# Graph layer on one core: the transposed one-hot moves from VectorE to ScalarE in four pieces, and GpSimd's gather waits move onto its index copies

## The diff under test

VectorE's one instruction for `hotT` is gone, and its third product follows the first of two additions directly. ScalarE makes `hotT` in four pieces of 512 columns, each by two activations, |place - row| and then max(0, 1 - that), with a wait on its own first result between them; the pieces stand between the weights' exponential, the one-hots `hot` and the borders. TensorE waits for a piece before each quad. On GpSimd the two empty instructions ahead of each quad's first gather are gone, the waits come ahead of an index copy, and each index copy comes ahead of the gather that it followed.

```diff
 @block.sync
-                        wait(sp, S.hotT_made, n)
+                        wait(sp, S.hotT_made, QUADS * n)
                         sp.dma_start(locrow[:, :], ...)
 @block.gpsimd
                     for u in range(steps):
                         if u % 4 == 0:
+                            pool.wait_ge(S.pv_made, QUADS * c + u // 4 + 1 - 2 * QUADS)
                             pool.wait_ge(S.idx_ready, U * c + u - 2 * U + 4)
-                            pool.nop(nofuse=True)
-
-                            pool.wait_ge(S.pv_made, QUADS * c + u // 4 + 1 - 2 * QUADS)
-                            pool.nop(nofuse=True)
-                        pool.indirect_dma_start(slot[par][:, u, :], ...)
                         if u + 8 < steps:
                             index(c, par, u + 8)
                         elif steps == U:
                             index(c + 1, 1 - par, u + 8 - U)
+                        elif u % 4 == 0:
+                            pool.nop(nofuse=True)
+                        pool.indirect_dma_start(slot[par][:, u, :], ...)
 @block.scalar
+                def turned_hots(n, q):
+
+                    four = slice(4 * q * 128, 4 * (q + 1) * 128)
+                    if q == 0:
+                        act.wait_ge(S.loc_in, 16 * n + 16)
+                    act.activation(locrow[:, four], locrow[:, four], ACT.Abs, bias=m.iota_p[0:TT, 0:1], scale=-1.0).then_inc(S.loc_far, 1)
+                    act.wait_ge(S.loc_far, QUADS * n + q + 1)
+                    wait(act, S.q_spread, QUADS * (n - 1) + q + 1)
+                    act.activation(flat(hotT[:, 4 * q:4 * q + 4, :]), locrow[:, four], ACT.Relu, bias=m.one_col[0:TT, 0:1],
+                                   scale=-1.0).then_inc(S.hotT_made, 1)
                 def body(n, par, turn):
                         act.activation(bm[:, :], bm[:, :], ACT.Exp, scale=float(HD) ** -0.5).then_inc(S.chain_act, 1)
+                    if follows:
+                        turned_hots(n + 1, 0)
+                    if exists(c):
                         hots(c, 1)
+                    if follows:
+                        turned_hots(n + 1, 1)
                     if exists(n):
                         borders(n)
+                    if follows:
+                        turned_hots(n + 1, 2)
                     if exists(c, 2):
                         hots(c, 2)
+                    if follows:
+                        turned_hots(n + 1, 3)
 @block.vector
-                def turned_hots(n):
-
-                    dve.wait_ge(S.loc_in, 16 * n + 16)
-                    wait(dve, S.q_spread, QUADS * n)
-                    dve.tensor_scalar(flat(hotT[:, :, :]), locrow[:, :], m.iota_p[0:TT, 0:1], None, ALU.is_equal).then_inc(S.hotT_made, 1)
                     if exists(c, 0):
                         add(c, 0, 0, wins)
-                    if exists(n) and exists(n + 1):
-                        turned_hots(n + 1)
+                    if exists(n, 3):
+                        product(n, par, turn, 3)
                     if exists(c, 0):
                         add(c, 0, 1, wins)
                     if exists(n, 3):
-                        product(n, par, turn, 3)
                         reduce(n, 3)
 @block.tensor
-                    if q == 0:
-                        pe.wait_ge(S.hotT_made, n + 1)
+                    pe.wait_ge(S.hotT_made, QUADS * n + q + 1)
```

More of the change, by code:

```diff
@@ L882, in gather @@
                         if u % 4 == 0:
+                            pool.wait_ge(S.pv_made, QUADS * c + u // 4 + 1 - 2 * QUADS)
                             pool.wait_ge(S.idx_ready, U * c + u - 2 * U + 4)
-                            pool.nop(nofuse=True)
-                            pool.wait_ge(S.pv_made, QUADS * c + u // 4 + 1 - 2 * QUADS)
-                            pool.nop(nofuse=True)
-                        pool.indirect_dma_start(slot[par][:, u, :], None, m.kv_d,
-                                                bass.IndirectOffsetOnAxis(ap=m.idx[:, par, u:u + 1].bitcast(U32), axis=0)).then_inc(S.arrived[par * QUADS + u // 4], 16)
                         if u + 8 < steps:
@@ L893, in gather @@
                             index(c + 1, 1 - par, u + 8 - U)
+                        elif u % 4 == 0:
+                            pool.nop(nofuse=True)
+                        pool.indirect_dma_start(slot[par][:, u, :], None, m.kv_d,
+                                                bass.IndirectOffsetOnAxis(ap=m.idx[:, par, u:u + 1].bitcast(U32), axis=0)).then_inc(S.arrived[par * QUADS + u // 4], 16)
                 for u in range(8):
@@ L941, in cleared @@
                                        m.one_col[0:TT, :].to_broadcast([TT, words]), ACT.Copy, scale=0.0).then_inc(S.agg_zero, 1)
+                def turned_hots(n, q):
[7 more added lines that the diff above has]
+                                   scale=-1.0).then_inc(S.hotT_made, 1)
                 def body(n, par, turn):
                     c, b = n - 1, n - 2
+                    follows = exists(n) and exists(n + 1)
                     if exists(b, 3):
@@ L962, in body @@
                         cleared()
+                    if follows:
+                        turned_hots(n + 1, 2)
                     if exists(c, 2):
                         hots(c, 2)
+                    if follows:
+                        turned_hots(n + 1, 3)
+                for q in range(QUADS):
+                    turned_hots(0, q)
                 act.wait_ge(S.at_const, AT_CONST)
@@ L1103, in body @@
                     if exists(n, 3):
-                        product(n, par, turn, 3)
                         reduce(n, 3)
-                turned_hots(0)
                 dve.wait_ge(S.at_const, AT_CONST)
@@ L1651 @@
 borders_made loc_in hotT_made q_spread prod_made reduced sc_turned chain chain_pe chain_act
-pv_made hot_abs hot_made summed added idx_ready at_const rescaled q_max q_first q_second q_third kpart_made agg_zero rstd_made rms_made tbl_copied flags_clear""".split()
+pv_made hot_abs hot_made summed added idx_ready at_const rescaled loc_far q_max q_first q_second q_third kpart_made agg_zero rstd_made rms_made tbl_copied flags_clear""".split()
 class Signals:
@@ L1675, in __init__ @@
          self.sc_turned, self.chain, self.chain_pe, self.chain_act, self.pv_made,
-         self.hot_abs, self.hot_made, self.summed, self.added, self.idx_ready, self.at_const, self.rescaled,
+         self.hot_abs, self.hot_made, self.summed, self.added, self.idx_ready, self.at_const, self.rescaled, self.loc_far,
          self.q_max, self.q_first, self.q_second, self.q_third, self.kpart_made, self.agg_zero, self.rstd_made, self.rms_made,
```

## The computation

```python
r, c = (edge_index[:, 0], edge_index[:, 1])      # source, target
qe = q[:, c, :]
ke = k[:, r, :]
ve = v[:, r, :]
sim = jnp.einsum('hed,hed->eh', qe, ke) * scale
m = jax.ops.segment_max(sim, c, num_segments=bs)
p = jnp.exp(sim - m[c])
s = jax.ops.segment_sum(p, c, num_segments=bs)
attn = p / s[c]
out_e = attn.T[..., None] * ve
agg = jax.ops.segment_sum(out_e, c, num_segments=bs)
```

## The kernel as it stood

| what | value |
|---|---|
| median of 3 runs | 1402.76 us (1398.46 to 1413.37) |
| the profiled execution | 1391.57 us, span 1389.8 us |
| busy, PE / DVE / ACT / POOL | 71% / 63% / 34% / 47% of the span |
| DVE, ACT and POOL busy in 500 to 700 us | 143.78, 71.21 and 125.37 us of 200 |
| mean granted TensorE clock | 0.819 |

### One profiled run, no edit

How to read it: one execution, slowest core, us unless ns; L and a number is a source line. 1 busy time by engine, 2 the same in 40 slices (tenths; PEclk the granted TensorE clock), 3 DMA queues, 4 the chain that set the end, 5 groups by cost and what they waited for, 6 DMA issues and landing times. The chain is left out here.

```text
span 1389.8 us, 18792 instructions
## 1 busy us (share of the span) xinstructions
PE 989.9 (71%) x4183; PEld 686.4 (49%) x4184; DVE 878.2 (63%) x1736; ACT 474.2 (34%) x1294; POOL 654.2 (47%) x1037
## 2 busy tenths in 40 slices
PE   1899646666667675666667666657768839999996
PEld 1455423444445454454445444445545836667764
DVE  2679627766867786776687766767867342433543
ACT  2465415333433342333343333323432402222121
POOL 1516265456775676665576656675410011332221
PEclk9999768767977887777797867877889558999998
DMA  4242360445665565655466655665403350443220
GB/s 151 82 105 73 104 195 15 122 138 143 174 184 156 168 180 165 169 151 159 139 191 170 186 139 154 164 176 162 123 1 108 121 195 24 150 139 101 101 98 7
DMA packets 82666, 183.55 MB, mean 132 GB/s; under 512 B 11862, under 2 KB 46476, under 8 KB 82629
## 3 DMA queue, kind: packets, MB, share of 16 engines
q0 software_dynamic: 39488, 126.26, 33.1%
q1 hardware_dynamic: 40297, 54.53, 12.0%
q10 hardware_dynamic: 2844, 2.35, 0.6%
HBM read 166.03 MB, written 20.85 MB: 134 GB/s over the span
## 5 line engine op out<-in xcount | busy, mean ns | idle before, releaser
L888 POOL DMA_INDIRECT slot<-kv_d,idx x408 | 401.3, 983 | 264.7 <-DVE at_pv L996 185.0
L1129 PE MATMUL at_pa<-at_pv,at_hot 128*125 128x264 f32 x880 | 307.9, 496 | 205.1 <-issue 111.0
L1129 PEld LDWEIGHTS at_pa<-at_pv,at_hot 128*125 128x125 f32 x880 | 197.4, 242 | 289.1 <-issue 153.8
L1119 PE MATMUL at_pq<-q,at_hotT 125*128 x1320 | 196.6, 313 | 10.7 <-POOL at_sign L874 6.7
L980 DVE TENSOR_TENSOR at_prod<-at_pq,slot 128x1024 f32<-128x1024 f32 x110 | 134.0, 1218 | 80.1 <-remote 55.8
L1119 PEld LDWEIGHTS at_pq<-q,at_hotT 125*128 125x128 bf16 x1320 | 142.7, 112 | 51.3 <-issue 16.6
L1010 DVE TENSOR_TENSOR agg<-agg,at_pa 125x264 f32 x220 | 92.9, 422 | 95.4 <-remote 69.6
L918 ACT ACTIVATE at_hot<-at_habs,one_col 128x500 f32<-128x500 f32 x110 | 78.3, 712 | 219.2 <-PE at_pa L1129 130.1
L996 DVE TENSOR_TENSOR at_pv<-slot,at_pp 128x1056 f32<-128x1056 f32 x110 | 136.8, 1244 | 8.2 <-PE at_pp L1152 3.0
L914 ACT ACTIVATE at_habs<-iota_w,nloc_e 128x125 f32<-128x125 f32 x440 | 138.1, 384 | 3.4
L987 DVE TENSOR_REDUCE at_sc<-at_prod 128x32 f32<-128x1024 f32 x110 | 133.5, 1213 | 2.0
(11 more groups left out here) (289 smaller groups left out, 1316.8 us busy)
## 6 DMA issues: line engine op xcount, KB each, us to landing
slot<-in_w SPq DMA_DIRECT2D x16, 1024.0 KB
locrow<-loc_d SPq DMA_DIRECT2D x28, 500.0 KB
slot<-kv_d,idx POOLq DMA_INDIRECT x408
kv_d<-vst SPq DMA_DIRECT2D x25, 128.9 KB
base<-in_x SPq DMA_DIRECT2D x5, 625.0 KB
kv_d<-kst SPq DMA_DIRECT2D x25, 125.0 KB
row_d<-base SPq DMA_DIRECT2D x5, 625.0 KB
out<-base SPq DMA_DIRECT2D x5, 625.0 KB
```

Of the source, the lines that this page charges most:

```text
L888: pool.indirect_dma_start(slot[par][:, u, :], None, m.kv_d, bass.IndirectOffsetOnAxis(ap=m.idx[:, par, u:u + 1].bitcast(U32), axis=0)).the ...
L1119: mm = pe.matmul(pq[q % 2][:, u * D:(u + 1) * D], hotT[:, 4 * q + u, :], at(m.q3, wins[u // 2])[:, part, :], start=(part == 0), stop=(part ...
L1129: mm = pe.matmul(pa[p % 2][:, 0:H * VW], hot[:, u % 8, :], pv[:, u % 8, :, :].rearrange("p h c -> p (h c)"), start=(u % 2 == 0), stop=(u % ...
```

## Measured

The edit cost 2.0% of the run time.

The kernel after takes 1432.10 us (median of 10 runs, 1415.53 to 1441.48), the kernel before 1398.89 us (10 runs, 1393.29 to 1416.85). The ratio is 1.0205, 95% interval 1.0155 to 1.0254: it is slower, by about 2%.

A forecast was written before the change was run, and what follows sets the result against it. No engine is full; a ring of waits between VectorE and the others sets the round. VectorE's 20 to 32 us, two thirds lasting, against 4 us for ScalarE: 1402.8 - 18, about 1385 us, 8 in 10 between 1362 and 1405.

The forecast's parts named there:

- VectorE's saving: Attention rounds: the 0.75 us one-hot leaves VectorE and the last product moves up, 0.75 to 1.2 us for each of 27 rounds.
- The sum: Whole kernel: about two thirds of VectorE's 20 to 32 us should last, 1402.8 - 18, about 1385 us.
- the row with the 5.12 us wait: VectorE's round end: an addition that has waited, then the one-hot, then the last product, which sets the next chunk's scores.
- 5.7 us of work in a round: ScalarE: eight added activations of 512 columns for a chunk, priced by the 712 ns of the 500-column one.
- The price on the time: ScalarE's pieces: behind the exponential, weights not delayed, one-hots of the sums 1.5 to 3 us later; 4 us in all.
- The mechanism that was forecast: GpSimd, a quad's first gather: 0.3 us off freed slot to gather, showing only in rounds where a product waits for it.
- the 0.48 us that the moved product would cover: VectorE's round end: the product takes the one-hot's place and covers the 0.48 us that the second addition waited.
- The way to the other side: Later pieces and load of places delay ScalarE's one-hots and TensorE's sums about 1 us a round: 1420 us; slower chance 0.13.

## Review

### Why the prediction was wrong

The main cause of the loss is the one-hot's move from VectorE to ScalarE: with it alone, GpSimd's loop and VectorE's order as before, the kernel took 1427.47 us, 1.0213 of the kernel before (1.0145 to 1.0282), and the whole change took 1432.10 us, 1.0205 (1.0155 to 1.0254). In the profiles some 10 us of it are lost once, at the start, 6 of them on ScalarE's own queue. The rest is about 1 us in a round with the move alone: VectorE works 0.7 us less in a round than before (20.4 for 21.1) and stands idle 1.7 us more (9.7 for 8.1), mostly for signals of TensorE that come late. Why the move lengthens these waits is not shown.

**What a shorter VectorE brings.** The forecast took 0.75 to 1.2 us for each of 27 rounds as VectorE's saving, let two thirds of it last, and came to 1385 us. That is the step that failed. VectorE's work did fall, from 21.1 to 20.3 us in a round with the whole change, but its idle time rose from 8.1 to 10.5 us: with VectorE's one-hot cut to a sixteenth, 756 to 260 ns, and nothing else changed, the kernel became slower, 1.0094 (1.0062 to 1.0125). The sum was loose as well: two thirds of 20 to 32 us are 13 to 21, and less the 4 us counted for ScalarE 9 to 17, where 18 us was taken off. In every round there is a stretch in which TensorE's signals come 2 to 10 us after the matmuls' place in the trace. If it falls on a chunk's last spread (the matmuls that spread the queries over four steps of edges, ahead of a product of VectorE), VectorE still has work and waits about 5 us; if it falls on the next chunk's first spread, VectorE has nothing left and mostly waits 8 to 10. Rounds of the second kind are 2.8 us longer (31.5 for 28.7 us, means of some 120 rounds each, from eleven profiles). Before, 7 of 24 rounds ended so; with the one-hot cut, 14; after, 15. At 2.8 us a round, an estimate, that is about half of the 40.6 us that the 24 rounds lost in the profiles; the other rounds are longer as well, 29.4 us for 28.0. A reading that fits, and that no run tested by itself, is that a saving ahead of such a wait is given back by it, and that a small shift of the engines against each other can put the wait where it costs more. The trace of before had the sign: 109 of 600 us of VectorE's waits were put down to "remote". The prediction read its saving off the row with the 5.12 us wait and did not ask what ended that wait.

**What ScalarE's pieces cost.** The forecast was 5.7 us of work in a round, 4 us in all on the time. The work was right: 706 and 722 ns for the two activations of a piece, of which there are four. The price on the time was mis-sized, in two ways.

At the start, ScalarE works in order: its piece for the second chunk waits 5.75 us for the row of places, and behind it stand five clearings of the sums (6.05 us), two more pieces, and only then the row that VectorE's scans of the first chunk wait for. The first chunk's scans wait 4.60 us for it, chunk 1's first product and its second are 12.8 us apart for 6.5, and from chunk 1 to chunk 2 it takes 34.9 us for 24.1. In all four kernels with the one-hot on ScalarE the two products are 12.8 to 13.2 us apart, in all seven without it 6.5 to 7.8. The other 4.5 us of that way stand behind a late signal of TensorE, and most of them are there too with VectorE's one-hot cut and ScalarE as before. The prediction took a round from the middle and not the first. A start with the clearings or pieces in another order was not tried.

In the rounds, no wait of TensorE for a piece and none of ScalarE for a row of places appears from 300 to 900 us, and ScalarE's time by itself is not the cause: unread activations of the same size and place made the kernel 1.0052 (1.0010 to 1.0094), and with VectorE's one-hot cut as well the time was 1.0002 (0.9939 to 1.0065). What the move has beyond both, in the rounds, is TensorE's wait ahead of each quad instead of each chunk, the pieces' own waits, and the load of places that follows the last piece. Which of these lengthens the rounds was not tried, and stays open.

**GpSimd's part.** The forecast gave it almost nothing. Alone it made the kernel faster, 0.9887 (0.9833 to 0.9940), some 16 us. The mechanism that was forecast, 0.3 us less from a freed slot to its gather, had the wrong sign: in the traces the gather started 0.745 us after VectorE's signal before (mean of 38 waits), and 0.90 us after it with GpSimd's part, alone (40 waits) or in the whole change (39), because the copy of 0.18 us now comes in between. How the part gains is not settled.

**VectorE's order.** The forecast counted the 0.48 us that the moved product would cover as a gain. The moved product alone made the kernel 1.0047 (1.0003 to 1.0091), a small loss.

**The way to the other side** that was named, later pieces holding back ScalarE's one-hots and TensorE's sums by 1 us in a round, has about the right size by luck (1 us in each of 27 rounds would be 1430 us and not the 1420 named), and the wrong road: next to nothing waits for the one-hots of the sums. In 300 to 900 us of after there is one wait of TensorE's weight load for them, 0.5 us.

**What the late stretch is** stays open. It does not come with the gathers' bytes: with rows of 130 instead of 520 words, and 52 GB/s instead of 160 to 167, the first spread was late in 19 of 24 rounds, the kernel took 1415.20 us, 1.0127 (1.0028 to 1.0226), and with the change 1441.68 us, still 1.9% more. As many gathers ran as before, so the gathers as such are not excluded. Nor is the load of 500 KB of places needed for it: that is under way at a late first spread (in after its packets run from 607.1 to 616.3 us, and the signal comes at 616.1), but not at the late last spread from 629.4 to 635.9 us, where gathers alone move data. Nor does a lower clock of TensorE begin it: from 606.6 to 612.0 us of that late stretch the granted clock was 1.00 of full speed, the level of 2.4 GHz. In some of the late stretches single instructions of TensorE's sequencer took 550 to 730 ns in the trace, for a median of 46; some of SyncE's did too, in part outside of such stretches; VectorE's, ScalarE's and GpSimd's did not. Whether the recording of the trace has a part in it was not tried.

### What to carry to other kernels

Where no engine is full, time a saving by what ends the wait behind it, not by the instruction's own length; a wait that the profile can't name ("remote") has to be traced to its signal before anything is moved toward it. Work moved to an idle engine that runs in order has to be placed for the first round too, where other one-time work stands in the same queue. Parts of one change should be timed one by one: here one part gained 1.1%, one lost 2.1%, and single edits moved the time by 0.5 to 0.9% without adding up.

### What was not expected of the hardware

The place of a matmul in the trace is not when it is done. After the change, TensorE's spread for a chunk's first quad was recorded as over at 606.6 us, its signal at 616.1; four later matmuls, recorded from 608.97 us on, had theirs at 616.3. The Trainium skill, in "Perfetto Trace Analysis", section "Per-instruction lifecycle", says that the profiler estimates a matmul's end instead of observing it; the trace agrees that the recorded end is no observation, with signals 2 to 10 us behind it in a stretch of each round.

VectorE's one-hot held up some of GpSimd's gathers. In before 12 of 408 gathers took over 1.2 us (1.26 to 1.49 for a median of 0.97), and all twelve overlapped that instruction, as 14 of the others did that took 1.03 us or less; with the instruction cut to 128 columns, and after the change, none took over 1.01 us. The Trainium skill, in the "GPSIMD Engine Reference", section Specifications, says that GpSimd's interfaces to the on-chip memory are shared with VectorE, with contention when VectorE's instruction runs in a mode that takes two ports or has two inputs in that memory. The trace shows such contention, up to 1.49 us for 0.97, but not in which mode the instruction ran. Relief from it was not worth time here: the kernel with the cut instruction was the slower one.

A gather's time on GpSimd hardly changed with its bytes: 972 ns on average with rows of 130 words, 984 with 520, and its median step from one gather to the next inside a quad 1.32 and 1.33 us.
